# Adding the neighbours, the token normalisation and the routes' logits as one stage, with gamma and beta on Pool

### What does this kernel compute?

```python
def _layernorm(x, axis=-1, eps=1e-05):
    m = jnp.mean(x, axis=axis, keepdims=True)
    v = jnp.var(x, axis=axis, keepdims=True)
    return (x - m) / jnp.sqrt(v + eps)
...
    def _L1_gnn_ref(feat, W_self, W_neigh, src, dst):
        ...
        neigh = summed / jnp.maximum(deg, 1.0)[:, None]
        return h_self + neigh

    def _L1_ffn_ref(x, gamma, beta, Wr, br, W1, b1, W2, b2):
        ...
        mu = jnp.mean(x, axis=-1, keepdims=True)
        var = jnp.mean(jnp.square(x - mu), axis=-1, keepdims=True)
        xn = (x - mu) * jax.lax.rsqrt(var + EPS) * gamma + beta
        logits = jnp.einsum('bsd,de->bse', xn, Wr) + br
        top_vals, top_idx = jax.lax.top_k(logits, K)
        w = jax.nn.softmax(top_vals, axis=-1)
        ...
    x = x + _L1_gnn_ref(_layernorm(x, axis=-1), L1_gnn_W_self, L1_gnn_W_neigh, src, dst)
    x = x + _L1_ffn_ref(_layernorm(x, axis=-1)[None], L1_ffn_gamma, L1_ffn_beta, ...)[0]
```

### Which lines change?

The three stages become one. VectorE adds the neighbours of one pair ahead, takes a pair's statistics, and after every four pairs works out the scales of that chunk; ScalarE takes the roots and normalises five pairs behind; Pool multiplies by gamma and adds beta; TensorE transposes the rows where they lie, with no staging copy; ScalarE copies the transposed rows out of PSUM; VectorE chooses the experts seven pairs behind. The loops of the stage are written out, not run by a counter. The helper `NormTail` serves the first expert layer already; it gains a source apart from its target, a second epsilon and lags of its own. The load of W1 waits until all neighbours are added. The function `add_neighbours` and the call of `layer_norm` at this place go.

```diff
@@ -1487,10 +1487,11 @@
 
 
     CHUNK = 4
-    ROOT_LAG, APPLY_LAG = 2, 7
-
-    def __init__(self, c, s, name, taken, gb, bb, add_to=None):
+
+    def __init__(self, c, s, name, taken, gb, bb, add_to=None, source=None, normed_twice=False, lags=(2, 7)):
         self.c, self.taken, self.gb, self.bb, self.add_to = c, taken, gb, bb, add_to
+        self.source, self.normed_twice = c.rows_a if source is None else source, normed_twice
+        self.ROOT_LAG, self.APPLY_LAG = lags
         self.chunks = -(-GROUPS2 // self.CHUNK)
         self.loaded, self.step, self.var_ready, self.rooted, self.scaled, self.normed, self.made, self.affine = (
             s.sem(f"{name}_{n}") for n in ("gain", "tail_step", "var", "root", "scaled", "normed", "made", "affine"))
@@ -1513,7 +1514,12 @@
         do(v.tensor_tensor(tmp, tmp, tmp, ALU.mult))
         do(v.tensor_tensor(rstd, st[:, 2, :], st[:, 5, :], ALU.add))
         do(v.scalar_tensor_tensor(rstd, tmp, D / 4.0, rstd, ALU.mult, ALU.add))
-        do(v.tensor_scalar(rstd, rstd, 1.0 / D, LN_EPS, ALU.mult, ALU.add))
+        if self.normed_twice:
+            do(v.tensor_scalar(rstd, rstd, 1.0 / D, None, ALU.mult))
+            do(v.tensor_scalar(tmp, rstd, LN_EPS, LN_EPS * LN_EPS, ALU.mult, ALU.add))
+            do(v.tensor_tensor(rstd, rstd, tmp, ALU.add))
+        else:
+            do(v.tensor_scalar(rstd, rstd, 1.0 / D, LN_EPS, ALU.mult, ALU.add))
         v.sem_inc(self.var_ready, 1)
 
     def scales(self, v, do, k):
@@ -1531,8 +1537,8 @@
     def apply(self, a, g):
         a.wait_ge(self.scaled, g // self.CHUNK + 1)
         for t in (2 * g, 2 * g + 1):
-            rows = self.c.rows_a[:, t * D:(t + 1) * D]
-            a.activation(rows, rows, ACT.Identity, bias=self.c.nbias[:, t:t + 1],
+            rows, source = self.c.rows_a[:, t * D:(t + 1) * D], self.source[:, t * D:(t + 1) * D]
+            a.activation(rows, source, ACT.Identity, bias=self.c.nbias[:, t:t + 1],
                          scale=self.c.rstd[:, t:t + 1]).then_inc(self.normed, 1)
 
     def vector_after(self, v, do, g):
@@ -2164,29 +2170,7 @@
                 v.wait_ge(ready, NT)
 
 
-def add_neighbours(c):
-
-    nc = c.nc
-    sums = c.rows_b[:, 0:NT * SUMW].rearrange("p (t n) -> p t n", t=NT)
-    inv = c.small[:, 0:NT]
-    with Semaphores(nc) as s:
-        step, added = s.sem("neigh_step"), s.sem("neigh_added")
-        with nc.Block() as block:
-            @block.vector
-            def _(v):
-                do = Chain(v, step)
-                do(v.tensor_scalar(inv, sums[:, :, D], 1.0, None, ALU.max))
-                do(v.reciprocal(inv, inv))
-
-                def add(t):
-                    to = c.rows_c[:, bass.ds(t * D, D)]
-                    v.scalar_tensor_tensor(to, c.rows_b[:, bass.ds(t * SUMW, D)], inv[:, bass.ds(t, 1)], to,
-                                           ALU.mult, ALU.add).then_inc(added, 1)
-                tiles_of_ten(v, 0, NT, add)
-                v.wait_ge(added, NT)
-
-
-def token_routes(c, gates, wr, br, w1):
+def token_routes(c, gates, gamma, beta, wr, br, w1):
 
 
 
@@ -2197,7 +2181,10 @@
     lg = c.scores[:, 24:56].rearrange("p (b t n) -> p b t n", b=2, t=2)
     mx = c.scores[:, 56:88].rearrange("p (b t n) -> p b t n", b=2, t=2)
     mi = c.scores[:, 88:120].bitcast(U32).rearrange("p (b t n) -> p b t n", b=2, t=2)
-    rows = [c.scores[:, 128 + k * 512:640 + k * 512] for k in range(2)]
+    gb, bb = c.scores[:, 128:128 + D], c.scores[:, 128 + D:128 + 2 * D]
+    sums = c.rows_b[:, 0:NT * SUMW].rearrange("p (t n) -> p t n", t=NT)
+    inv = c.small[:, 2 * NT:3 * NT]
+    SCORE_LAG = 7
     rows_t = c.scores[:, 1152:2176].rearrange("p (b n) -> p b n", b=2)
     iota8 = c.scores[:, 2176:2184]
     val = c.scores[:, 2184:2184 + 2 * NT].rearrange("p (t n) -> p t n", n=2)
@@ -2215,12 +2202,12 @@
     chosen = take(NT * NE)
     before = take(P)
     ones = take(P)
-    real = take(NT)
+    real = c.scores[:, 768:768 + NT]
     per_tile = take(NT * NE, "p (n t) -> p n t", n=NE)
     upto = take(NT * NE, "p (n t) -> p n t", n=NE)
     n_rows, n_tiles, start, tiles_to = (take(NE) for _ in range(4))
     limit = c.small[:, 3 * NT:4 * NT]
-    slot_no = c.stats[:, 0:SLOT_TILES]
+    slot_no = c.scores[:, 640:640 + SLOT_TILES]
     ended = c.rows_b[:, 8192:8192 + SLOT_TILES * NE].rearrange("p (s n) -> p s n", n=NE)
     wider = c.rows_b[:, 9216:9216 + NT * NE].rearrange("p (n t) -> p n t", n=NE)
     expert_f = c.rows_b[:, 9728:9728 + 4 * (SLOT_ROUNDS + 1)]
@@ -2234,13 +2221,16 @@
         gate = sem("gate")
         ranked, marked, w_loaded = sem("ranked"), sem("marked"), sem("w_loaded")
         s1, ask, exped = sem("s1"), sem("ask"), sem("exped")
-        f = Front(c, s, "tok", rows, rows_t, c.rows_a)
+        added, taken, turned, copied, used = (sem(n) for n in ("added", "stats", "turned", "copied", "used"))
+        tail = NormTail(c, s, "tok_norm", taken, gb, bb, source=c.rows_c, normed_twice=True, lags=(1, 5))
         with nc.Block() as block:
             @block.sync
             def _(sp):
+                tail.load(sp, gamma, beta)
                 sp.dma_start(wr_sb, wr.rearrange("(k p) n -> p k n", p=P)).then_inc(loaded, 16)
                 sp.dma_start(br_sb, row_bc(br)).then_inc(loaded, 16)
 
+                sp.wait_ge(added, NT)
                 sp.dma_start(c.rows_b[:, 0:NE * 2 * HE].rearrange("p (e k n) -> p e k n", e=NE, k=2),
                              w1.rearrange("e (k p) n -> p e k n", p=P)).then_inc(w_loaded, 16)
                 sp.wait_ge(w_loaded, 16)
@@ -2252,31 +2242,46 @@
                 pool.iota(slot_no, [[1, SLOT_TILES]], base=0, channel_multiplier=0,
                           allow_small_or_imprecise_dtypes=True).then_inc(iotas, 1)
                 pool.iota(iota8, [[1, NE]], base=0, channel_multiplier=0, allow_small_or_imprecise_dtypes=True).then_inc(iotas, 1)
+                tail.gain_and_shift(pool)
 
             @block.scalar
             def _(a):
-                groups(a, lambda g, parity, last: f.stage(a, g, parity))
+                def copy(g):
+                    a.wait_ge(turned, g + 1)
+                    need(a, used, g - 1)
+                    at = g % 2 * 512
+                    a.activation(rows_t[:, g % 2], c.ps[:, at:at + 512], ACT.Copy).then_inc(copied, 1)
+                for g in range(GROUPS2):
+                    tail.scalar_after(a, g)
+                    if g >= SCORE_LAG - 1:
+                        copy(g - SCORE_LAG + 1)
+                for g in range(GROUPS2 - SCORE_LAG + 1, GROUPS2):
+                    copy(g)
                 a.wait_ge(ask, 1)
                 a.activation(w1_, w1_, ACT.Exp).then_inc(exped, 1)
 
             @block.tensor
             def _(pe):
-                f.start_pe(pe)
+                def flip(g):
+                    pe.wait_ge(tail.affine, g + 1)
+                    need(pe, copied, g - 1)
+                    turn(pe, c, c.rows_a[:, g * 2 * D:(g + 1) * 2 * D], g % 2).then_inc(turned, 1)
+
+                def logits(g):
+                    pe.wait_ge(copied, g + 1)
+                    need(pe, lg_done, g - 1)
+                    for u in range(2):
+                        at = (2 + g % 2) * 512 + u * NE
+                        for k in range(2):
+                            x = rows_t[:, g % 2, k * 2 * P + u * P:k * 2 * P + u * P + P]
+                            mm = pe.matmul(c.ps[:, at:at + NE], x, wr_sb[:, k, :], start=(k == 0), stop=(k == 1))
+                    mm.then_inc(used, 1)
                 pe.wait_ge(loaded, 32)
-                f.turn(pe, 0, 0)
-
-                def body(g, parity, last):
-                    if not last:
-                        f.turn(pe, g + 1, 1 - parity)
-                    pe.wait_ge(f.copied, g + 3)
-                    pe.wait_ge(lg_done, g + 1)
-                    for u in range(2):
-                        at = (2 + parity) * 512 + u * NE
-                        for k in range(2):
-                            x = rows_t[:, parity, k * 2 * P + u * P:k * 2 * P + u * P + P]
-                            mm = pe.matmul(c.ps[:, at:at + NE], x, wr_sb[:, k, :], start=(k == 0), stop=(k == 1))
-                    mm.then_inc(f.used, 1)
-                groups(pe, body)
+                flip(0)
+                for g in range(GROUPS2):
+                    if g + 1 < GROUPS2:
+                        flip(g + 1)
+                    logits(g)
 
                 pe.wait_ge(marked, 1)
 
@@ -2286,21 +2291,28 @@
             @block.vector
             def _(v):
                 do = Chain(v, step)
-                f.start_copies(v)
-                v.sem_inc(lg_done, 2)
-                v.wait_ge(loaded, 32)
-                v.wait_ge(iotas, 4)
-                f.copy(v, 0, 0)
+                tail_do = Chain(v, tail.step)
+                do(v.tensor_scalar(inv, sums[:, :, D], 1.0, None, ALU.max))
+                do(v.reciprocal(inv, inv))
                 S1 = 6
 
-                def body(g, parity, last):
```

(41 more changed lines are left out.)

### What does the profiler show before the change?

The page is one execution under the profiler, slowest core; times in us unless marked ns, Lnnn a source line. Parts: engine busy times, 40 slices in busy tenths (PEclk is TensorE's granted clock), DMA queues, the critical chain, the costliest instruction groups (busy, mean ns, idle before and its releaser), DMA issues. The chain is left out here.

```text
span 5992.5 us, 93885 instructions
## 1 busy us (share of the span) xinstructions
PE 4505.5 (75%) x23436; PEld 3409.7 (57%) x23437; DVE 3875.6 (65%) x7190; ACT 2042.4 (34%) x4777; POOL 2938.7 (49%) x2826
## 2 busy tenths in 40 slices
PE   0789999999589999999859859664655555356996
PEld 0656666666476666666649859653433343334554
DVE  6678888888667888888766657695444444732332
ACT  0145555555415555555533324330000000223332
POOL 0067777776017777777400012306777777053332
PEclk6899999999899999999979979896677777558998
DMA  6466666665246666666430030013333333133333
GB/s 93 161 195 198 192 190 190 191 190 172 62 159 202 197 192 189 190 192 191 128 96 0 0 112 1 8 37 96 102 104 104 104 104 104 43 125 85 54 54 83
DMA packets 357916, 732.54 MB, mean 122 GB/s; under 512 B 73235, under 2 KB 205225, under 8 KB 357377
## 3 DMA queue, kind: packets, MB, share of 16 engines
q0 software_dynamic: 194912, 575.52, 34.0%
q1 hardware_dynamic: 156372, 143.87, 8.7%
q10 hardware_dynamic: 6350, 9.60, 0.5%
HBM read 627.96 MB, written 107.19 MB: 123 GB/s over the span
## 5 line engine op out<-in xcount | busy, mean ns | idle before, releaser
L1009 POOL DMA_INDIRECT rows_a<-kv_scratch,att_idx x848 | 863.0, 1018 | 888.0 <-ACT att_idx L1046 643.0
L752 POOL DMA_INDIRECT rows_a<-k_scratch,sage_sum_idx x832 | 797.8, 959 | 452.5 <-issue 450.1
L1009 POOL DMA_INDIRECT rows_c<-kv_scratch,att_idx x816 | 877.1, 1075 | 268.5 <-issue 241.9
L1467 PE MATMUL ps<-rows_a 128*128 128x258 f32 x1664 | 612.0, 532 | 466.9 <-DMA rows_a<-k_scratch,sage_sum_idx 325.2
L1147 PE MATMUL ps<-attention_rows_b,att_work 128*128 x3328 | 851.4, 396 | 49.1 <-DVE att_work L1255 30.4
L1066 ACT ACTIVATE attention_rows_b<-ps x1664 | 649.3, 390 | 588.0 <-PE ps L1161 409.0
L1467 PEld LDWEIGHTS ps<-rows_a 128*128 128x128 f32 x1664 | 419.0, 264 | 659.6 <-DVE sage_rows_b L1445 410.4
L1445 DVE TENSOR_TENSOR sage_rows_b<-sage_rows_b,ps 128x258 f32 x832 | 353.0, 424 | 557.5 <-PE ps L1467 355.2
L1147 PEld LDWEIGHTS ps<-attention_rows_b,att_work 128*128 128x128 f32 x3328 | 598.4, 192 | 164.5 <-issue 88.9
L1161 PE MATMUL ps<-rows_a,att_work 128*128 128x264 f32 x1696 | 515.8, 430 | 63.1 <-issue 51.9
L1161 PE MATMUL ps<-rows_c,att_work 128*128 128x264 f32 x1632 | 504.6, 429 | 36.5 <-issue 30.1
(11 more groups left out here) (418 smaller groups left out, 9492.5 us busy)
## 6 DMA issues: line engine op xcount, KB each, us to landing
kv_scratch<-rows_c SPq DMA_DIRECT2D x100, 256.0 KB
slot_in<-rows_c SPq DMA_DIRECT2D x1, 13674.0 KB
rows_a<-slot_in SPq DMA_DIRECT2D x106, 129.0 KB, 2.0
rows_a<-kv_scratch,att_idx POOLq DMA_INDIRECT x848
rows_a<-k_scratch,sage_sum_idx POOLq DMA_INDIRECT x832, 2.7
rows_c<-kv_scratch,att_idx POOLq DMA_INDIRECT x816
h_scratch<-rows_a SPq DMA_DIRECT2D x2, 6400.0 KB
rows_a<-h_scratch SPq DMA_DIRECT2D x50, 256.0 KB
```

The lines of the kernel that those rows point to most:

```text
L752: pool.indirect_dma_start(ring[:, slot, 0:D], None, table, bass.IndirectOffsetOnAxis(ap=idx[:, slot:slot + 1], axis=0)).then_inc(landed[sl ...
L1009: pool.indirect_dma_start(r.halves[h][:, u, 0:KV], None, c.kv_dram[:, :], bass.IndirectOffsetOnAxis(ap=idx[:, slot:slot + 1], axis=0)).the ...
L1467: mm = pe.matmul(c.ps[:, to:to + nw], s_buf[:, q, u, :], rhs, start=True, stop=True)
```

### How fast was the old version?

| | before |
|---|---|
| time, median of 3 runs | 5998.88 us (5998.45 to 6000.68) |
| span of the profiled execution | 5992.5 us |
| busy PE, DVE, ACT, POOL | 75%, 65%, 34%, 49% of the span |

### What was predicted before the run?

VectorE was taken to set the fused stage's pace: about 80 us of work, 8 us of waits and an end of 14 and 5 us gave 107 to 110 us instead of 143, hence 5965 us, range 5954 to 5982.

### What happened to the run time?

New time over old: 0.9975, so close to no change.

The changed kernel takes 5983.5 us (median of 12 runs, 5979.97 to 5986.34) where the kernel before takes 5998.95 us (12 runs, 5992.64 to 6004.32). The ratio is 0.9975 with a 95% interval of 0.9967 to 0.9982: faster by 15.4 us, where 34 us were forecast; 5983.5 us lies 1.5 us beyond the upper end of the range.

A forecast was written before the change was run, and what follows sets the result against it.

The forecast's parts named there:

- The stages become one pipeline, which VectorE bounds: From adding the neighbours to the choosing loop's end: stages run one after another for 143 us become one pipeline.
- Pool's two passes, 70 us in all, run beside VectorE's work and add nothing to it: Gamma and beta on Pool: 2.7 to 2.8 us a pair, 70 us in sum, staying behind VectorE's pace.
- this rival: Pool and VectorE hinder each other on SBUF: 92 plus 70, 162 us, near 6018 us; slower by over 0.2%: chance 0.04.
- VectorE's work up to the last round of scales is about 80 us: VectorE's adding, statistics, scales and choosing up to the last scales: 25 x 1.46 + 18 + 17 x 1.49 us.
- 8 us of waits while each chunk's first pair passes from engine to engine: In the pipeline, each chunk's first pair passes through five engines before it can be chosen: 8 us allowed.
- The end takes 19 us, at Pool's pace: Stage's end: last five pairs at Pool's pace, 14 us, then 5 us to turn, copy, multiply and choose the last.
- The rest of the kernel moved up as expected: After the stage: what follows is unchanged and moves up; W1's load should land before it is read.

### Why was the prediction wrong: Pool's passes were taken as free?

The main cause: while Pool passes over 128x512 elements, VectorE's operations with two inputs in SBUF and its copies inside SBUF stand still. The stage, from the first operation of adding the neighbours to the end of choosing the experts, should have been cut from 143 us to between 107 and 110 us; it took 127.9 us, and 29.0 us of that are VectorE standing still beside Pool. With Pool's two passes left out and all else equal, the stage took 98.9 us and the kernel 5957.8 us.

- **The stages become one pipeline, which VectorE bounds: right.** In the changed kernel VectorE was busy 17.92 of 20 us, and TensorE, which had held the old logits loop at 10.00 of 10 us, 11.17 of 20.
- **Pool's two passes, 70 us in all, run beside VectorE's work and add nothing to it: this step failed.** Pool's own price was nearly right (65.5 us in all, 2.62 us a pair). But the adding of neighbours took 843 ns a tile instead of 480 ns, 40.1 us in all, and the two small copies behind the choosing about 370 instead of 170 ns. Eleven passes set beside the adding in the kernel before made it 27.7 us instead of 19.9 us, while the same passes beside the statistics left these at 16.43 us. The prediction had named this rival, but only in a form in which all work of both engines adds up (6018 us), and gave it little chance. What happened lies between: only some kinds of operation wait, so Pool's 65.5 us cost VectorE 29.0 us.
- **VectorE's work up to the last round of scales is about 80 us: nearly right**, 76.5 us where Pool made no pass.
- **8 us of waits while each chunk's first pair passes from engine to engine: wrong.** In the changed kernel VectorE waited for no logits before the last scales. The lag of seven pairs was long enough.
- **The end takes 19 us, at Pool's pace: size nearly right, cause wrong.** It took 22.4 us, and just as long without Pool's passes. ScalarE first makes five pairs' normalisations (5.0 us) before it copies the next logits' rows out, and then the last seven pairs follow, most of them at TensorE's 2.45 us. Putting the copies between the normalisations shortened the end to 16.5 us where Pool made no pass, but only to 20.4 us where it did.

The account: predicted 80 + 8 + 19 = 107 us; measured 76.5 of work + 29.0 of stalls + 22.4 of end = 127.9 us. The 8 us of waits that did not come hid part of the error: without them the forecast would have been 99 us. The rest of the kernel moved up as expected: the time fell by 15.4 us and the stage by 15.1 us.

Most of what Pool took over was given back. With gamma and beta on VectorE in the same fused stage it took 135.2 us, 2.8 us of them a wait for beta, so relieving VectorE of 34.4 us of passes shortened the stage by 7.3 us at most. It could be had in full without Pool: with gamma and beta as scale and bias of the copies out of PSUM, behind the transposes, the kernel took 5959.1 us and the stage 99.4 us; with the last copies moved up between the last normalisations, 5951.1 us and 93.0 us.

### What carries over to other kernels?

Before an elementwise pass moves from VectorE to Pool, list what VectorE does at the same time: if much of it has two inputs in SBUF or copies inside SBUF, count the part of the pass that these overlap as lost. Statistics of rows, maxima with their indices and operations with one of two inputs in PSUM ran beside the passes here at no cost; one input in SBUF alone is no assurance, since copies wait too. The sign in a profile is an operation whose mean duration doubles between two runs while its shape stays; a "busy" share does not show that it stands still: VectorE counted 95.5 us as busy where 66.5 us did the same work without Pool's passes. A factor and a shift per feature cost no time that could be told where a transposed copy had to be made anyway and the engine that makes it had slack: 5959.1 us with them, 5957.8 us with gamma and beta left out.

### What did the hardware show that I had not expected?

Which VectorE operations wait depends on what Pool does. The additions with two SBUF inputs (128x256, 0.40 us in a row) waited for Pool's passes, which read and write (40.1 us for 50), and did not wait for Pool's fills, which only write (21.8 us for 50). Copies and casts of 4 columns waited for both: about 170 ns with Pool idle, 369 and 377 ns on the mean beside passes, 446 and 507 ns beside fills. An operation with one input in SBUF and a constant waited for a fill as well (0.52 us instead of 0.20 us for 50 columns). The statistics (412 ns beside passes, 417 ns without) and the operation with an input in PSUM (167 and 170 ns) did not wait for passes, nor did the maxima of 8 columns and their indices (160 ns in both).

The Trainium skill, "SBUF — State Buffer", section "Who interferes with whom", states this rule: VectorE and GpSimd share a pair of ports, and a VectorE instruction with two SBUF inputs contends with a GpSimd instruction that reads SBUF and not with one that only writes it. It also says that copies, casts and operations of a tensor with a scalar can enter modes that use both of VectorE's port pairs, and that in these modes they contend with GpSimd. The runs agree with both as to which operations wait, with the numbers above; the modes themselves show in no trace. They agree too with its statement that an operation with at most one SBUF input, outside those modes, does not contend (16.43 us of statistics with and without passes).
